# Mask fills earlier, weight preparation in pieces, and the keys expanded by ScalarE

**Trace summary.** How to read it: one execution, slowest core, us unless ns; L and a number is a source line. 1 busy time by engine, 2 the same in 40 slices (tenths; PEclk the granted TensorE clock), 3 DMA queues, 4 the chain that set the end, 5 groups by cost and what they waited for, 6 DMA issues and landing times.

```text
span 239.7 us, 7880 instructions
## 1 busy us (share of the span) xinstructions
PE 210.3 (88%) x2984; PEld 146.3 (61%) x2984; DVE 181.7 (76%) x500; ACT 115.3 (48%) x209; POOL 129.5 (54%) x208
## 2 busy tenths in 40 slices
PE   0799999696989899898579889979879999999995
PEld 0345456474766676675356667657647766777665
DVE  4685554997689988979977997888578877768742
ACT  2647333553484676666505766525521443334430
POOL 7998544767458868958825698684631011110000
PEclk9999999999799999999968999999999999999999
DMA  5775229622414644530020002000000111011111
GB/s 144 174 166 108 53 40 227 129 68 70 120 34 119 135 117 104 125 80 1 3 56 22 3 3 68 14 3 0 3 3 0 48 44 44 10 33 44 44 44 44
DMA packets 24976, 15.24 MB, mean 64 GB/s; under 512 B 2799, under 2 KB 23376, under 8 KB 24944
## 3 DMA queue, kind: packets, MB, share of 16 engines
q1 hardware_dynamic: 23520, 14.32, 25.1%
q0 software_dynamic: 704, 0.23, 0.6%
q10 hardware_dynamic: 720, 0.25, 0.5%
HBM read 9.54 MB, written 2.10 MB: 49 GB/s over the span
## 4 chain that ended last, share of the span: by engine, by line
PE 59%; DVE 15%; DMA 8%; ACT 5%; issue 5%; SPq 4%; POOL 3%; DVEq 0%; ACTq 0%; POOLq 0%
PE pAV L1136 11%; PE pAV L1058 10%; PE pST L1128 5%; PE pAV L1066 5%; PE pS L1128 5%; DVE rden L773 5%; PE pST L1035 5%; DMA X<-in_x_dram 4%; DVE KX L722 3%; PE pS L1019 3%; SPq L349 2%; ACT PT L558 2%; DMA selmax<-in_sel_dram 2%; PE pAV L1089 2%; PE pST L1030 2%
## 5 line engine op out<-in xcount | busy, mean ns | idle before, releaser
L428 POOL TENSOR_TENSOR PT<-PT 104x256 f32<-104x256 f32 x64 | 46.7, 729 | 46.8 <-ACT PT L558 46.7
L558 ACT ACTIVATE PT<-pST 104x768 f32<-104x768 f32 x64 | 48.5, 811 | 24.0 <-PE pST L1044 24.0
L746 DVE TENSOR_REDUCE nmax<-pS 128x4 bf16<-128x312 f32 x96 | 44.0, 469 | 5.5 <-PE pS L1016 4.6
L773 DVE RECIPROCAL rden<-pAV 128x128 f32<-128x128 f32 x32 | 30.6, 958 | 13.0 <-PE pAV L1066 11.9
L1058 PE MATMUL pAV<-PT,vx 104*32 104x128 f32 x768 | 30.2, 294 | 3.7 <-DVE X L757 0.9
L441 POOL TENSOR_TENSOR vx<-CV,headv 104x384 f32<-104x384 f32 x32 | 32.6, 1019 | 0.7 <-issue 0.7
L1019 PE MATMUL pS<-KM,QM 128*128 128x312 bf16 x84 | 23.0, 309 | 9.3 <-DVE nmax L746 7.3
L1035 PE MATMUL pST<-QT,KX 32*104 32x128 f32 x768 | 29.7, 291 | 0.0
L1058 PEld LDWEIGHTS pAV<-PT,vx 104*32 104x32 f32 x768 | 21.4, 116 | 11.8 <-issue 11.3
L1136 PE MATMUL pAV<-w2T,r 128*128 128x128 f32 x240 | 28.3, 275 | 0.1
L1035 PEld LDWEIGHTS pST<-QT,KX 32*104 32x104 f32 x768 | 28.1, 185 | 0.1
(11 more groups left out here) (150 smaller groups left out, 354.6 us busy)
## 6 DMA issues: line engine op xcount, KB each, us to landing
CV<-in_ctx_dram SPq DMA_DIRECT2D x24, 104.0 KB
KM<-KXb SPq DMA_DIRECT2D x28, 78.0 KB, 2.1
out_dram<-X SPq DMA_DIRECT2D x7, 256.0 KB, 2.3
CV<-in_ctx_dram SPq DMA_DIRECT2D x12, 100.0 KB
QM<-QTb SPq DMA_DIRECT2D x28, 32.0 KB, 1.9
CV<-in_ctx_dram SPq DMA_DIRECT2D x16, 52.0 KB
C<-in_ctx_dram SPq DMA_DIRECT2D x1, 616.0 KB
X<-in_x_dram SPq DMA_DIRECT2D x2, 256.0 KB, 3.6
```

Source lines behind the costliest of these rows:

```text
L428: nc.gpsimd.tensor_tensor(PT2[b % 2][:, pair], PT[b % 2][:, pair, 0], PT[b % 2][:, pair, 1], ALU.add).then_inc(s_PT2, 1)
L558: nc.scalar.activation(PT[b % 2][:, pair].rearrange("r g j q -> r g (j q)"), st[0:JR, pair, 0:NJ * SQ], ACT.Exp, scale=float(D) ** -0.5).t ...
L746: nc.vector.tensor_reduce(nmax[b % 2][:, g, 0:GH], pMaxima[g][:, 0:GK].rearrange("p (j v k) -> p v j k", j=NJ, k=KJ), AX.XY, ALU.max, nega ...
L773: nc.vector.reciprocal(rden[:], pAV[:, SQ:2 * SQ]).then_inc(s_rden, 1)
```

**Timings so far.**

| quantity | before |
|---|---|
| time, median of 3 (lowest to highest) | 239.45 us (239.14 to 244.22) |
| the profiled execution, and its span | 241.73 us, 239.7 us |
| busy in the span: TensorE, VectorE | 210.3 us (88%), 181.7 us (76%) |
| busy in the span: ScalarE, GpSimd | 115.3 us (48%), 129.5 us (54%) |
| mean granted TensorE clock | 0.979 |
| TensorE busy from 20 to 40 us | 20.0 us, 209 matmuls |
| TensorE busy from 40 to 50, and from 50 to 60 us | 7.99 us (166 matmuls), 7.66 us (167 matmuls) |
| TensorE busy from 80 to 100 us | 18.33 us, 378 matmuls |
| TensorE busy from 100 to 120, and from 120 to 140 us | 16.10 us (330 matmuls), 17.43 us (289 matmuls) |
| granted clock from 120 to 140 us | 0.83 |

**Computes.**

```python
q = layernorm(x)                                     # (32, 128, 128); k and v are both ctx (32, 77, 128)
energy = einsum('nqhd,nkhd->nhqk', q, k)             # 16 heads of width 8
energy = where(mask == 0, -1e20, energy)
attn = softmax(energy / sqrt(128), axis=3)
x = x + tanh(g_xattn) * (einsum('nhql,nlhd->nqhd', attn, v) @ w_out.T + b_out)

def bitlinear(x, w_latent):
    scale = clip(mean(abs(w_latent), axis=1, keepdims=True), 1e-5, None)
    tern = clip(round(w_latent / scale), -1, 1)
    w = w_latent + (tern - w_latent)
    return x @ (w * scale).T

n = layernorm(x)
h = bitlinear(n, w_fc) + gate * (n @ v.T @ fast_b.T @ u.T)
x = x + tanh(g_ffn) * bitlinear(relu(h) ** 2, w_proj)
```

**Modification.**

- The fills of `KM` and `QM` move to earlier places: the second half of the first set and its queries into step 1, ahead of its second maximum; the second set to steps 1, 2 and 3.
- The last load of X (16 batches) is issued ahead of the first strip copies of keys and queries.
- The keys are expanded by four ScalarE copies from `pT`, one for each head of a group, scaled by a column of the head mask. TensorE transposes the keys ahead of the values' product of that step. ScalarE rounds them first thing in the next step, ahead of that step's exponentials.
- The weights are prepared in steps 9 to 15 and 17 to 24 in smaller pieces. The comparison that also subtracted is a plain comparison now, and GpSimd does the subtraction.

```diff
--- before.py
+++ after.py
@@ -49,11 +49,11 @@
 
 
 STRIP_THIRDS = ((0, 0, 1, 2), (0, 1, 2, 2))
-SMALL_STEPS = (2, 18, 19, 22)
-
-SCALES_FC, COMPARE_FC, SCALES_PROJ, COMPARE_PROJ = 19, 20, 21, 22
-THROUGH_FC, SCALE_FC, TURN_FC = (21, 22), 23, 26
-THROUGH_PROJ, SCALE_PROJ, TURN_PROJ = (24, 25), 26, 30
+SMALL_STEPS = (2, 10, 11, 14)
+
+SUM_FC, SCALES_FC, COMPARE_FC, SUM_PROJ, SCALES_PROJ, COMPARE_PROJ = 9, 10, (11, 13, 14, 15), 17, 18, (19, 21)
+ROUND_FC, SCALE_FC, TURN_FC = (17, 18, 19), 22, 23
+ROUND_PROJ, SCALE_PROJ, TURN_PROJ = (22, 23, 24), 26, 27
 EXP_LATE, VALUES_LATE, PROJECT_LATE = 1, 2, 3
 LAST_STEP = B - 1 + PROJECT_LATE
 
...
@@ -357,9 +359,9 @@
             load_pairs(0)
             load_c(2)
             load_pairs(1)
+            load_x(3)
             own_keys(1)
             own_queries(1)
-            load_x(3)
             load_pairs(2)
             own_keys(2)
             own_queries(2)
@@ -454,21 +456,17 @@
             t_fc, d_fc, t_proj, d_proj = tern[:, HID:], tern_d[:, HID:], tern[:, 0:HID], tern_d[:, 0:HID]
             w_fc_n, w_proj_n = wfc_n[:].rearrange("p t d -> p (t d)"), wpr_n[:]
 
-            def less_fc():
-                pool.wait_ge(s_compared, 1)
-                nc.gpsimd.tensor_tensor(d_fc, t_fc, w_fc_n, ALU.subtract).then_inc(s_less, 1)
-
-            def through_fc():
-                pool.wait_ge(s_less, 1)
-                nc.gpsimd.tensor_tensor(t_fc, w_fc_n, d_fc, ALU.add).then_inc(s_rounded, 1)
-
-            def less_proj():
-                pool.wait_ge(s_compared, 2)
-                nc.gpsimd.tensor_tensor(d_proj, t_proj, w_proj_n, ALU.subtract).then_inc(s_less, 1)
-
-            def through_proj():
-                pool.wait_ge(s_less, 2)
-                nc.gpsimd.tensor_tensor(t_proj, w_proj_n, d_proj, ALU.add).then_inc(s_rounded, 1)
+            def rounding(piece, compared, count, n, t, d, w):
+
+                if piece == 0:
+                    pool.wait_ge(compared, count)
+                    nc.gpsimd.tensor_tensor(t, t, d, ALU.subtract).then_inc(s_less, 1)
+                if piece == 1:
+                    pool.wait_ge(s_less, 2 * n + 1)
+                    nc.gpsimd.tensor_tensor(d, t, w, ALU.subtract).then_inc(s_less, 1)
+                if piece == 2:
+                    pool.wait_ge(s_less, 2 * n + 2)
+                    nc.gpsimd.tensor_tensor(t, w, d, ALU.add).then_inc(s_rounded, 1)
 
             def group_deviation(n):
                 pool.wait_ge(s_fvar, n + 1)
@@ -481,10 +479,10 @@
             for g in range(1, GROUPS):
                 load_sel(g)
             deviations(1)
+            pool.dma_start(wo_n[:], w_out).then_inc(s_w_out, 16)
             pool.dma_start(headv[:], c_headv).then_inc(s_headv, 16)
             for place in range(1, GH + 1):
                 pool.dma_start(CV[place * KJ - 1:place * KJ, :, NJ - 1], cr[0:1]).then_inc(s_pads, 16)
-            pool.dma_start(wo_n[:], w_out).then_inc(s_w_out, 16)
             pool.dma_start(fb_n[:], fast_b).then_inc(s_fast, 16)
             pool.dma_start(v_n[:], v).then_inc(s_fast, 16)
             pool.wait_ge(s_small, 1)
@@ -495,14 +493,10 @@
                 step(i)
                 if i == 4:
                     pool.dma_start(u_n[:], u.rearrange("(t p) n -> p t n", p=128)).then_inc(s_fast, 16)
-                if i == THROUGH_FC[0]:
-                    less_fc()
-                if i == THROUGH_FC[1]:
-                    through_fc()
-                if i == THROUGH_PROJ[0]:
-                    less_proj()
-                if i == THROUGH_PROJ[1]:
-                    through_proj()
+                if i in ROUND_FC:
+                    rounding(ROUND_FC.index(i), s_compared, HB, 0, t_fc, d_fc, w_fc_n)
+                if i in ROUND_PROJ:
+                    rounding(ROUND_PROJ.index(i), s_compared, HB + 2, 1, t_proj, d_proj, w_proj_n)
                 if i == B - 3:
                     group_deviation(0)
                 if i == B:
@@ -535,6 +529,15 @@
                     nc.scalar.activation(KXb[0][:, GK:], KX[0][:, GK:], ACT.Copy).then_inc(s_KXb, 1)
                 nc.scalar.activation(QT[n % 2][:].rearrange("p t q -> p (t q)"), bank, ACT.Copy).then_inc(s_QT, 1)
 
+            def expanded_keys(n):
+                act.wait_ge(s_TC, n + 1)
+                wait(act, s_ST, HALVES * TG * (n - 1))
+                for v in range(GH):
+                    last = nc.scalar.activation(
+                        KX[n % 2][:].rearrange("p (m v k) -> p m v k", v=GH, k=KJ)[:, :, v],
+                        pT[:, 0:TG * SKP].rearrange("p (m k) -> p m k", k=KJ), ACT.Copy, scale=headk[:, v:v + 1])
+                last.then_inc(s_KX, 1)
+
             def rounded_keys(n):
 
                 act.wait_ge(s_KX, n + 1)
@@ -592,6 +595,8 @@
                 nc.scalar.activation(w2T[:].rearrange("p t e -> p (t e)"), pT[:], ACT.Copy).then_inc(s_w2T, 1)
 
             def step(i):
+                if i > 0 and keys_of(i - 1) is not None:
+                    rounded_keys(keys_of(i - 1))
                 if batch(i - EXP_LATE):
                     exponentials(i - EXP_LATE, 0)
                     exponentials(i - EXP_LATE, 1)
@@ -611,8 +616,8 @@
                     w_proj()
                 for b in q_of(i):
                     queries(b)
-                if i > 0 and keys_of(i - 1) is not None:
-                    rounded_keys(keys_of(i - 1))
+                if keys_of(i) is not None:
+                    expanded_keys(keys_of(i))
                 if batch(i):
                     act.wait_ge(s_maxT, i + 1)
                     wait(act, s_ST, HALVES * (i - 1))
@@ -660,37 +665,46 @@
                 ins.then_inc(s_chain, 1)
                 dve.wait_ge(s_chain, links[0])
 
-            def row_scales(w, cols, size):
-
-                link(nc.vector.tensor_reduce(scale[:, cols], w, AX.X, ALU.add, apply_absolute_value=True))
+            def row_sums(w, cols):
+                nc.vector.tensor_reduce(scale[:, cols], w, AX.X, ALU.add, apply_absolute_value=True
+                                        ).then_inc(s_sums, 1)
+
+            def row_scales(n, cols, size):
+                dve.wait_ge(s_sums, n + 1)
                 link(nc.vector.tensor_scalar(scale[:, cols], scale[:, cols], 1.0 / size, 1e-5, ALU.mult, ALU.max))
                 nc.vector.tensor_scalar(half[:, 0, cols], scale[:, cols], 0.5, None, ALU.mult)
                 return nc.vector.tensor_scalar(half[:, 1, cols], scale[:, cols], -0.5, None, ALU.mult)
 
-            def scales_fc():
-                dve.wait_ge(s_w_fc, 16)
-                link(row_scales(wfc_n[:], slice(0, HB), D))
-
-            def scales_proj():
-                dve.wait_ge(s_w_proj, 16)
-                link(row_scales(wpr_n[:], slice(HB, HB + 1), HID))
-                link(nc.vector.tensor_scalar(scale[:, HB:], scale[:, HB:], tanhs[:, 1:2], None, ALU.mult))
-
-            def compare_fc():
-                for n in range(HB):
-                    cols = slice(HID + n * D, HID + (n + 1) * D)
-                    last = nc.vector.tensor_scalar(tern_d[:, cols], wfc_n[:, n], half[:, 1, n:n + 1], None, ALU.is_lt)
-                link(last)
-                for n in range(HB):
-                    cols = slice(HID + n * D, HID + (n + 1) * D)
-                    last = nc.vector.scalar_tensor_tensor(tern[:, cols], wfc_n[:, n], half[:, 0, n:n + 1],
-                                                          tern_d[:, cols], ALU.is_gt, ALU.subtract)
-                last.then_inc(s_compared, 1)
-
-            def compare_proj():
-                link(nc.vector.tensor_scalar(tern_d[:, 0:HID], wpr_n[:], half[:, 1, HB:], None, ALU.is_lt))
-                nc.vector.scalar_tensor_tensor(tern[:, 0:HID], wpr_n[:], half[:, 0, HB:], tern_d[:, 0:HID],
-                                               ALU.is_gt, ALU.subtract).then_inc(s_compared, 1)
+            def compare_fc(n):
+                cols = slice(HID + n * D, HID + (n + 1) * D)
+                dve.wait_ge(s_scales, 1)
+                nc.vector.tensor_scalar(tern_d[:, cols], wfc_n[:, n], half[:, 1, n:n + 1], None, ALU.is_lt)
+                nc.vector.tensor_scalar(tern[:, cols], wfc_n[:, n], half[:, 0, n:n + 1], None, ALU.is_gt
+                                        ).then_inc(s_compared, 1)
+
+            def weights(i):
+                if i == SUM_FC:
+                    dve.wait_ge(s_w_fc, 16)
+                    row_sums(wfc_n[:], slice(0, HB))
+                if i == SCALES_FC:
+                    row_scales(0, slice(0, HB), D).then_inc(s_scales, 1)
+                if i in COMPARE_FC:
+                    compare_fc(COMPARE_FC.index(i))
+                if i == SUM_PROJ:
+                    dve.wait_ge(s_w_proj, 16)
+                    row_sums(wpr_n[:], slice(HB, HB + 1))
+                if i == SCALES_PROJ:
+                    link(row_scales(1, slice(HB, HB + 1), HID))
+                    nc.vector.tensor_scalar(scale[:, HB:], scale[:, HB:], tanhs[:, 1:2], None, ALU.mult
```

(51 more changed lines are left out.)

**Effect.** Run time went down by 4.7%.

The change made the kernel faster: 228.89 us (226.69 to 229.11, 4 runs) against 239.86 us (239.14 to 244.22, 4 runs) for the kernel before, a ratio of 0.953 with a 95% interval of 0.945 to 0.961. The profiled execution took 229.11 us, with a span of 227.2 us.

What follows compares the result with a forecast made beforehand. The prediction took the attention stage to be bound by a ring through TensorE and VectorE. Four terms, 3.5, 2, 1 and 2.5 us, sum to 9 us: 239.45 - 9.0 = 230.5 us, range 224 to 237 us.

Steps and rivals of the forecast that it cites:

- keys to ScalarE, 3.5 of at most 7.2 us: Attention steps with key expansion: VectorE's 1.03 us falls away in seven steps, 7.2 us at most; about half kept, 3.5 us.
- X load issued earlier, 2 us: X load ending the chain's wait at 42.17 us goes out earlier; TensorE idled 2.0 us between 40 and 50 us; 2 us.
- fills no longer hold up the strip copies, 1 us: Between 50 and 60 us, where TensorE idled 2.3 us: filled masks no longer hold up strip copies, counted as 1 us.
- comparisons split, 2.5 us: Step with the comparisons, 8.87 us, 4.1 over a step with keys: split over several steps, counted as 2.5 us.
- The strongest way to end slower: ScalarE's copies and rounding delay seven steps by 2 us each, weight pieces lengthen seven more: 246.8 us; slower, chance 0.04.

**Why the prediction came out inside its range, and where its steps failed.**

The prediction was 230.5 us in a range of 224 to 237, faster; the kernel took 228.89 us. The direction and the sum held, the split did not: of the four terms one was worth a tenth of what it was given, one was put on the wrong link, and two were far too small.

**What made the kernel faster.** Two things. VectorE's mask fills no longer hold up the strip copies, nor the X load behind them in the SP queue: with fills and X load together put back in the changed kernel it took 237.08 instead of 228.89 us. And VectorE's comparisons of the weights no longer stand in one pile ahead of a maximum that TensorE waits for. To measure both with an equal start, filler multiplications that bring TensorE to full rate early were put into each kernel: the changed one took 223.48 us, with fills and X load put back 234.58, with the weights put back 228.92, and the kernel before 240.29. Where the time lay in the traces, divided by VectorE's reciprocal, which runs once in each step: without fillers the span fell by 12.5 us, 4.6 of them up to the reciprocal of step 9 and 7.9 behind it, where steps 21 to 23 gave 9.7 and the others cost 1.8; with fillers it fell by 15.2 us, 8.9 up to step 9 and 6.3 behind. So with an equal start the fills and the load are the main cause, and in the executions that were profiled without fillers the weights gave the larger part.

**Step "keys to ScalarE, 3.5 of at most 7.2 us".** Failed; in the changed kernel it is worth about 0.3 us. With the keys put back alone steps 3 to 33 of the trace took 127.73 us against 127.44 (the times, 224.15 to 230.72 us, spread too much to decide). The copies were sized well enough (527 ns each, 0.45 us estimated). What I did not weigh was the place of the transposes: they moved ahead of the values' product and wait there for VectorE's second maximum of the step. The step of a key expansion, 3.73 to 4.16 us with the keys put back, takes 4.60 to 4.91 us from step 8 on, while the next shrank from 4.74 to between 3.73 and 4.10. The chain shows that wait; a kernel with the transposes' place alone put back was not run. The other half of the step is that keys and weights were not independent: with fillers, steps 20 to 23 took 24.71 us in the kernel before and 23.05 us with the new keys and the old weights, so that `KX` cost 1.7 us more where it stood in one pile with the comparisons. The prediction had priced it alone.

**Step "X load issued earlier, 2 us".** The link was misread. The chain ended its wait on the X load, and I took the load's place for the cause. With the load alone back in its old place (and fillers) the kernel took 223.79 instead of 223.48 us at the median, though two of five times were near 227. The load had been late because the SP queue stood at the query strips, and they at a fill of VectorE: the chain shows the fill of `QM`, four SP issues, then the load. What the load's move is worth with the fills late, no run shows; it may have freed step 4 by itself.

**Step "fills no longer hold up the strip copies, 1 us".** The mechanism was right, the size was not. With this step and the last together, 3 us were counted, and they make 11.1 us with an equal start. With fillers, steps 8 and 9, where only the fills are late, took 3.6 us more with both put back; steps 4 and 5, where the fill and the load are links of one chain, 7.2 us more. Two things were missing. The late fill held the X load as well (step 4: 10.57 instead of 4.70 us). And each of these holes is followed by a half-rate stretch: the windows show nine matmuls in 4 us at clock 1.00 and then 0.55 and 0.60 for 8 us. I had counted idle time of TensorE alone (2.0 and 2.3 us), which leaves out the slow matmuls behind it, since they count as busy.

**Step "comparisons split, 2.5 us".** The place was right, the size was not: 5.4 us with an equal start. Most of it lies in steps 21 to 23, which took 7.47, 4.81 and 5.47 us with the weights put back and 3.73, 4.44 and 3.73 without. I had seen the slower product of 1.44 us and not counted it: the granted clock was 0.50 from 122 to 128 us in the kernel before. That the weight pieces would cost time in other steps was right: steps 11 and 15 of the changed kernel with fillers took 4.39 and 5.01 us, and 3.73 each with the weights put back. Splitting by itself is the smaller part: with all eight comparisons of `w_fc` behind one step, in their new form, the trace took 1.1 us more. They held VectorE for 1.6 us there, and 3.3 us in their old form and place (105.52 to 108.79 us with the weights put back). How much of the rest is the shorter form, the scales and projection weights in neighbouring steps, or GpSimd beside them, was not separated.

**Why the sum held all the same.** That is luck. 0.3 + 11.1 + 5.4 is 16.8 us, and only 11.0 were measured. In the profiled execution the changed kernel did not get the start that it could have: TensorE ran at half rate until 39 us, its reciprocal of step 4 stood at 43.38 us, and at 37.46 us with fillers; its other times, 226.69 us and more, lie above those with fillers too. The kernel before gains nothing by an early start (240.29 us with fillers, 238.89 without), because step 4 then waits for X. So about 5 us (228.89 against 223.48) stayed unused, which neither the prediction nor the diff could tell. The overestimated keys and this loss offset the two undersized terms. And the parts themselves add up to 16.8 us only because the extra 1.7 us of steps 20 to 23 meets 2.2 us less in steps 4, 5, 8 and 9 of the kernel before.

The strongest way to end slower that the prediction named, ScalarE holding up maxima and exponentials by 2 us in each key step, did not come: pairs of steps around a key expansion take the same as before within 0.2 us.

The Trainium skill, "TensorE: Matmul & The Clock Gate", section "What's actually happening", says that the throttled state is the default and that activity releases it. The traces here agree: 24 products of the transposed scores took 1.49 us as a group without fillers and 0.82 us behind them.

**What to carry to other kernels.**

Where a chain ends its wait on a DMA, look at what the issuing queue did before it: here a load was late because of a fill on another engine, two links up, and once the fill was early the load's place was worth 0.3 us at the median. Count a hole of TensorE twice in a sum, once as idle and once as the slow matmuls behind it (holes of 1.99, 2.83 and 3.94 us were followed by a lower granted clock here, one of 0.96 us was not), and read the number of matmuls beside busy time. When two variants differ by less than the scatter of one, divide the traces into steps by an instruction that runs once in each, or hold the start equal, before a median is believed: the medians without fillers said that the weights were worth nothing, and with fillers they were worth 5.4 us. And put a part back together with a neighbour before its worth is added to a sum: keys and weights shared one pile here, and neither was changed alone in the kernel before.

**What the runs showed of the hardware that was not expected.**

- The row of the granted clock shows 1.00 in stretches in which TensorE works at half rate. From 28 to 36 us in the kernel after it is 1.00, and 24 matmuls take 1.51 us that take 0.86 us later. After a hole later in the run the row does show 0.50, and the same 24 matmuls take 1.51 us there (the kernel before, 121.98 us). So for the first 40 us the duration of a known group is the better sign.
- When that first stretch ends is not fixed by the kernel: the values' product was at 0.86 us from 25.81 us on with the weights put back, and only after about 39 us in the changed kernel, though nothing in which the two differ acts before step 9. Each has one trace. Executions of the changed kernel with the comparisons of `w_fc` behind one step lay from 223.8 to 231.6 us, and those of the changed kernel with 60 fillers within 0.8 us.
- One form of instruction had two durations. The comparisons of 128x128, from the groups of instructions by form of the kernel before and then of the changed kernel with the weights put back:

```profile
L682 DVE TENSOR_SCALAR r<-wfc_n,half 128x128 f32<-128x128 f32 x4 | 2.9, 783 | 0.0
L686 DVE SCALAR_TENSOR_TENSOR r<-wfc_n,half,r 128x128 f32<-128x128 f32 x4 | 1.1, 348 | 0.0
```

```profile
L695 DVE TENSOR_SCALAR r<-wfc_n,half 128x128 f32<-128x128 f32 x4 | 0.9, 278 | 0.0
L699 DVE SCALAR_TENSOR_TENSOR r<-wfc_n,half,r 128x128 f32<-128x128 f32 x4 | 2.4, 651 | 0.0
```

  The same two forms change places. In the kernel before, GpSimd ran additions and multiplications of 128 to 384 columns from 117.1 to 119.9 us, beside the first form, and was idle until 121.2 us beside the second. With the weights put back it was idle from 105.1 to 106.9 us, beside the first, and ran from 106.9 us on beside the second. The Trainium skill, "SBUF — State Buffer", section "Who interferes with whom", says that such a VectorE operation can take a port pair that it shares with GpSimd, and that the one that starts later is blocked. The traces agree for large GpSimd operations. With the comparisons of `w_fc` behind one step, though, they kept 0.28 us beside a GpSimd power of 4 columns that ran for 1.16 us, so not every GpSimd instruction holds them up. No run moved GpSimd's work alone.
